# A fourth slot for the stacked operands of attention, a bf16 scratch for masked scores, and constants set ahead of GpSimd's loads

## The edit

`SLOTS` goes from 3 to 4: the stacks and the tiles of the maxima get a fourth slot, the fills of `qe` and `ke` grow by a third, group 3 is loaded right after group 2 instead of into a freed slot, and the schedule `LOAD` queues each later load by the end of the group four before it, not three (still not before its data are stored). `masked_scores` is bf16. GpSimd's four constants and the cast of `identb` move from behind its loads of group 0 to in front of them.

```diff
-SLOTS = 3
+SLOTS = 4
...
-    masked_scores = sb("masked_scores", [P, MASKED_BUFS, CH])
+    masked_scores = sb("masked_scores", [P, MASKED_BUFS, CH], BF16)
...
                 if TURN_MAXIMA[s] == (0, 1):
                     load(2)
+                if TURN_MAXIMA[s] == (1, 0):
+                    load(3)
...
-
-        pool.wait_ge(m["q_filled"], 1)
-        for c in range(NCH):
-
-            pool.wait_ge(first_stored[c], FIRST_STORED)
-            load_half(pool, 0, 1, upper_in[c], slice(c, c + 1))
-            if c == 0:
-                projected["thirds_left"]()
         nc.gpsimd.memset(zeros[:], 0.0).then_inc(zero_set, 1)
         nc.gpsimd.memset(no_token[:, 0:ROW - 1], 0.0).then_inc(row_set, 1)
         nc.gpsimd.memset(no_token[:, ROW - 1:ROW].bitcast(I32), B * T).then_inc(row_set, 1)
         nc.gpsimd.memset(power[:], -0.5).then_inc(power_set, 1)
         nc.gpsimd.tensor_copy(identb[:], ident[:]).then_inc(identb_set, 1)
+
+
+        pool.wait_ge(m["q_filled"], 1)
+        for c in range(NCH):
+
+            pool.wait_ge(first_stored[c], FIRST_STORED)
+            load_half(pool, 0, 1, upper_in[c], slice(c, c + 1))
+            if c == 0:
+                projected["thirds_left"]()
```

More of the change, by code:

```diff
@@ L759, in scale_outputs @@
             ).then_inc(scaled, 1)
+        nc.gpsimd.memset(zeros[:], 0.0).then_inc(zero_set, 1)
+        nc.gpsimd.memset(no_token[:, 0:ROW - 1], 0.0).then_inc(row_set, 1)
+        nc.gpsimd.memset(no_token[:, ROW - 1:ROW].bitcast(I32), B * T).then_inc(row_set, 1)
+        nc.gpsimd.memset(power[:], -0.5).then_inc(power_set, 1)
+        nc.gpsimd.tensor_copy(identb[:], ident[:]).then_inc(identb_set, 1)
         pool.wait_ge(m["q_filled"], 1)
@@ L768, in _ @@
                 projected["thirds_left"]()
[L769 to L773, removed]
         pool.wait_ge(zero_set, 1)
```

## The computation

```python
q = query @ wq + query @ Aq @ Bq * LORA_SCALE      # k, v likewise
q, k = apply_rope(q, sin, cos), apply_rope(k, sin, cos)
scores = jnp.einsum('bhqd,bhkd->bhqk', q, k) / jnp.sqrt(jnp.float32(dh))
scores = jnp.where(causal[None, None], jnp.float32(-1000000000.0), scores)
attn = jax.nn.softmax(scores, axis=-1)
out = jnp.einsum('bhqk,bhkd->bhqd', attn, v)
...
x = _layernorm(x + attention_1(x))
x = x + _msa(_layernorm(x, ln1_w, ln1_b), w_qkv, w_proj)    # 16 heads, no mask
x = x + _moe_mlp(_layernorm(x, ln2_w, ln2_b), gate_w, gate_b, w1, w2)
x = _layernorm(...)
```

## Where the time went without the edit

| what | us |
|---|---|
| median of three | 822.25 |
| the profiled execution, and its span | 824.7, 822.9 |
| TensorE / VectorE / ScalarE / GpSimd busy | 685.8 / 616.6 / 491.7 / 248.7 |
| last `rest` of the projections on VectorE, next free after `maxima` is primed | 39.3, 40.3 |
| first `masked_scores` on VectorE | 48.22 |
| scores of step 0 on TensorE | 75.84 |
| `ke<-parts_k`, issue to landing, min / median / max | 4.3 / 5.5 / 6.7 |
| fill of `ke` on GpSimd, of `qe` on VectorE | 5.21 at 4.17, 2.62 at 1.51 |
| granted TensorE clock, 150-160 / 160-170 / 170-180 | 1.00 / 0.83 / 1.00 |
| granted TensorE clock, 180-190 / 190-200 / 200-210 | 1.00 / 0.83 / 1.00 |

### One profiled run, no edit

How to read it: one execution, slowest core, us unless ns; L and a number is a source line. 1 busy time by engine, 2 the same in 40 slices (tenths; PEclk the granted TensorE clock), 3 DMA queues, 4 the chain that set the end, 5 groups by cost and what they waited for, 6 DMA issues and landing times. The chain is left out here.

```text
span 822.9 us, 15442 instructions
## 1 busy us (share of the span) xinstructions
PE 685.8 (83%) x5342; PEld 258.4 (31%) x5343; DVE 616.6 (75%) x1516; ACT 491.7 (60%) x660; POOL 248.7 (30%) x529
## 2 busy tenths in 40 slices
PE   6635988888878888888999999999999999640994
PEld 3301332232323322222332222222222221440984
DVE  4868887877846788988789999999999960430564
ACT  1501676666638765666887777777777789300441
POOL 4631233223475422227410000000000000255586
PEclk9955999999969998999999999999999999855998
DMA  5432601211201220210030201011010000523120
GB/s 127 111 84 87 198 23 38 60 21 41 57 4 47 91 59 1 56 54 10 2 114 24 54 6 45 16 28 34 18 43 1 2 2 1 159 72 117 54 85 23
DMA packets 35832, 42.59 MB, mean 52 GB/s; under 512 B 8807, under 2 KB 25752, under 8 KB 35760
## 3 DMA queue, kind: packets, MB, share of 16 engines
q1 hardware_dynamic: 32848, 36.82, 16.4%
q0 software_dynamic: 2304, 3.75, 1.4%
q10 hardware_dynamic: 608, 1.07, 0.6%
HBM read 28.74 MB, written 12.93 MB: 51 GB/s over the span
## 5 line engine op out<-in xcount | busy, mean ns | idle before, releaser
L984 ACT ACTIVATE probs<-st 128x1024 f32<-128x1024 f32 x448 | 393.1, 930 | 135.6 <-PE st L842 133.1
L1098 DVE TENSOR_REDUCE maxima<-mx 128x1 f32<-128x512 f32 x624 | 394.5, 683 | 27.3 <-PE mx L825 24.3
L859 PE MATMUL po<-probs,vt 128*9 128x512 f32 (+3 forms) x1792 | 218.3, 560 | 4.6 <-POOL probs L717 4.3
L825 PE MATMUL mx<-km,qm 64*128 64x512 bf16 (+3 forms) x840 | 158.4, 368 | 46.7 <-DVE maxima L1098 28.9
L842 PE MATMUL st<-qm,km 64*128 64x512 bf16 (+3 forms) x896 | 161.5, 360 | 1.5 <-DVE maxima L1094 0.9
L842 PE MATMUL st<-qe,ke 64*128 64x512 bf16 (+3 forms) x896 | 161.4, 360 | 0.0
L825 PEld LDWEIGHTS mx<-km,qm 64*128 64x128 bf16 x840 | 47.8, 93 | 250.8 <-issue 133.4
L1094 DVE CUSTOM_DVE_ANT_0 masked_scores<-mask,mx 128x256 f32<-128x256 f32 (+3 forms) x216 | 96.4, 488 | 33.5 <-PE mx L825 32.7
L698 POOL TENSOR_TENSOR msplit<-negmax,zeros 128x16 bf16<-128x16 f32 x32 | 7.1, 221 | 277.2 <-DVE negmax L1103 277.2
L717 POOL TENSOR_SCALAR_AFFINE_SELECT probs<-probs 128x256 f32<-128x256 f32 x128 | 50.8, 409 | 101.1 <-ACT probs L984 100.6
L842 PEld LDWEIGHTS st<-qm,km 64*128 64x128 bf16 x896 | 45.9, 95 | 40.7 <-ACT probs L984 18.5
(11 more groups left out here) (186 smaller groups left out, 630.1 us busy)
## 6 DMA issues: line engine op xcount, KB each, us to landing
qm<-parts_q SPq DMA_DIRECT2D x60, 96.0 KB
km<-parts_k SPq DMA_DIRECT2D x60, 96.0 KB
w<-in_L_ffn_w SPq DMA_DIRECT2D x8, 512.0 KB, 7.8
qe<-mparts SPq DMA_DIRECT2D x192, 2.0 KB
slots<-no_token SPq DMA_DIRECT2D x1, 2955.5 KB, 14.6
moe_taken<-slots SPq DMA_DIRECT2D x23, 128.5 KB, 2.1
qm<-parts_q SPq DMA_DIRECT2D x30, 64.0 KB
km<-parts_k SPq DMA_DIRECT2D x30, 64.0 KB
```

The lines of the kernel that those rows point to most:

```text
L825: nc.tensor.matmul(bank(key)[:, 0:w], qm[rows, n % SLOTS, qb // QPC, pair, qb % QPC * P:qb % QPC * P + P], km[rows, n % SLOTS, pair, ck * ...
L859: mm = nc.tensor.matmul(po[VW * j:VW * j + VD, q0:CH], vt[:, b, kb, H // 2 * half + PAIRS * g + pair, :], probs[:, (2 * s + pair) % PROBS, ...
L984: nc.scalar.activation(probs[:, (2 * s + pair) % PROBS, :, 0:w], st[pair][:, :, 0:w], ACT.Exp).then_inc(exp_done, 1)
L1098: nc.vector.tensor_reduce(to, scores, X, ALU.max).then_inc(taken(key)[0], 1)
```

## Forecast, written ahead of the run

TensorE was the engine to follow, in program order with VectorE's maxima close behind and GpSimd's queue gating its start. 822.25 - 3 (opening) - 6 (groups) = 813.3 us; predicted 813.5, 808.5 to 820 in 8 cases of 10.

## Timing with the edit

The edit saved 1.1% of the run time.

The kernel takes 812.32 us, the median of four (812.21 to 813.53), against 821.89 us of before in its comparison (four, 819.97 to 823.46): ratio 0.9888, 95% interval 0.9864 to 0.9911. The profiled execution took 813.53 us with a span of 811.7 us.

A forecast was written before the change was run, and what follows sets the result against it.

The forecast's parts named there:

- the opening: Start of the attention: identity cast ahead of GpSimd's load issues, first chunk's maxima 7 us earlier, net gain about 3 us.
- Main cause: loads queued one group earlier: First layer's groups: TensorE's 6.9 us of load waits vanish, part returns as maxima waits, some clock returns; together about 6 us.
- The scratch and the longer fills: Costs: longer fills lie early, before their engines' idle time; bf16 scratch's operation is paced by its PSUM input; counted zero.
- The strongest way to the other side: Second chunk's loads land later than the median, removed waits all return as waits for the maxima; kernel stays at 822 us.

## Review

### Why the prediction was right, and where its steps missed

The forecast was 813.5 us, from 822.25 less 3 us in the opening and 6 us at the groups; measured were 812.32 us, against 821.89 of before in the same comparison. The main cause is the time at which the groups' loads are queued: with everything else kept and only the loads put back to their old steps, the kernel took 818.68 us (816.47 to 822.13, against 812.21 to 813.53), so 6.4 us of the 9.6 were lost. What the forecast said, step by step:

- **Main cause: loads queued one group earlier.** The forecast was that TensorE's five waits for a group's last load, 6.9 us in all, vanish, that part comes back as waits for VectorE's maxima and some clock is regained, 6 us net. The cause holds, and its size was right or somewhat small. With the constants put back behind GpSimd's loads, so that only slot, loads and scratch are new, the kernel took 813.82 us against 821.66, 7.8 us less. With four slots but the loads queued at the old steps it took 818.68 us, 6.4 us more than the whole change, and the five waits were back. What came back as waits for the maxima was nearly nothing, 28.9 us before and 29.4 after, and the clock gave as expected: where the clock had not fallen behind the wait (group 3's, 1.31 us) the kernel gained 1.4 us, and where it had (1.48 and 1.71 us for groups 4 and 5) it gained 2.6 us each. Another 1.9 us of the profile's gain fall in group 4, without any such wait, at a clock of 0.93 instead of 0.86; profiles of kernels with late loads show both clocks there, so it is not shown that the loads brought it. Four of five waits went; that of group 8 stayed at 2.04 us, since its load is bound by a store and not by a slot, which the schedule would have told.
- **The opening.** The forecast was that the first chunk starts 7 us earlier, that the second waits for its last load until about 52.3 us, and that 3 us are left. The trace has 6.9 us, 52.53 us and 2.63 us. But the 3 us compare unlike rows: TensorE began the second chunk at 54.06 us before, and 55.28 is its second unit, so TensorE's own start moved by 1.5 us (to 52.53), where the forecast's load time gives 1.8. VectorE, which was still busy with the first chunk, took the second's first maximum at 55.27 us before and at 53.15 after, 2.1 us earlier. The last 0.5 us came elsewhere: GpSimd split the first chunk's maxima while TensorE stood still, and 0.59 us of idle time that VectorE had at 57.5 us before are gone. In the times the step was worth about 1.5 us with four slots (813.82 to 812.32, ranges that just overlap). With three slots the constants alone gave nothing measurable (822.03 against 821.66, interval of the ratio 0.9972 to 1.0024), though the thirty times of the three kernels with moved constants and late loads have a median of 820.0 against 821.5 for the 37 of before. By the times, the term of 3 us was about twice too large; since the start of an opening moves by a microsecond or more from one execution to the next with the arrival of the input, single profiles cannot decide it. A small slip did no harm: a load issued at 33.4 us and 5.5 us on its way is there at 38.9 us and not at 39.5, both before VectorE is free.
- **Not foreseen: the price of the extra load.** The load of group 3 now stands on SyncE's queue ahead of the six transfers that carry group 1's second maxima. SyncE issued these from 107.63 us, though they were ready at 102.1, and TensorE waited 2.03 us for them. With that load queued behind them the wait was gone. The time was 811.86 us, only 0.5 us less and within the ranges. In its profile the lead of 3.1 us at group 3 shrinks to 1.3 at group 4, which ran at a clock of 0.86 and not 0.93; whether that is chance is not shown.
- **The scratch and the longer fills.** Counted as zero. The operation takes 488 ns in the mean with either type, over 216 of them. The forecast's reason, that the operation is paced by its input in PSUM, is not told apart from others by any run. "VectorE: DVE Perf Modes" of the Trainium skill, in "What auto-detection actually checks", has the engine take its mode of two packed elements if every tensor is 16-bit; mask and scores stay f32 here, so by that rule a bf16 output alone changes no rate, and the trace agrees, 96.4 us busy before and after. The fill of `ke` grew from 5.21 to 6.91 us and ended at 11.1 us, long before GpSimd's next work at 23 us. But VectorE's copy `wk_rot` runs until that fill ends: it ended at 9.46 us in all three profiles with the short fill, and at 11.17 or 11.18 in all four with the long one. After the whole change TensorE had other work to wait for there. In the kernel with the loads late, whose inputs came earlier, it waited 1.25 us for `wk_rot`, so the longer fill is not always free.

The sum came out within 1.2 us in part by luck: the opening was taken too large, and the gain at the groups came out at 6.4 to 7.8 us and not 6. The strongest way to the other side, loads later than the median and every removed wait returned, did not happen: the second chunk's last load was used 5.3 us after its issue, with 5.5 assumed.

Open: two kernels with the constants moved and the loads late came out at 818.68 us (four slots, bf16 scratch) and 822.03 us (three slots, f32 scratch), and one in between with three slots and the bf16 scratch at 819.48. The ranges overlap widely, no duration in the profiles accounts for the difference, and whether a small part of the gain lies in the scratch or in places in memory is not settled. At group 4 the two profiles with the f32 scratch have a mean clock of 0.86 and four of the five with the bf16 scratch 0.90 or more, which is too few to tell.

### What to carry to other kernels

A short wait for a late transfer can cost more than its length, so look at the granted clock just behind it before taking it as the price, and in more than one profile, since the clock does not fall each time. When another buffer moves a bulk load forward, look at what small, urgent transfers it passes on the issuing engine's queue, and put it behind them. A gain read at one place of one profile is worth only what the scatter of that place allows; many runs of each part of the change tell it.

### What the hardware showed that was not expected

- Waits of only 1.48 and 1.71 us on TensorE, between stretches where it was busy, were followed by about 3.4 us at 1.2 GHz, and one of 1.31 us was not. It is no matter of length alone. Over the seven profiles, all six waits of 1.96 us and more for a load of `ke` in the groups were followed by such a fall. Of the four of 1.25 us and less none was. Of those between 1.29 and 1.74 us five were (1.29, 1.30, 1.48, 1.51, 1.71) and eight were not (1.31, 1.34, 1.42, 1.44, 1.56, 1.59, 1.66, 1.74). The wait of 1.30 us, for group 8 before, was followed by a granted clock of 0.76 and 0.56 over 305 to 310 and 310 to 315 us, which is some 6.8 us at the lower level. "TensorE: Matmul & The Clock Gate" of the Trainium skill describes in "HAM oscillation — how this bites in real kernels" a kernel whose waits for a DMA, about 3 to 5 us each, drop TensorE's clock behind them. The traces here agree that such a wait can do it, and show it for shorter ones.
- Kernels whose loads came late scattered more than those whose loads came early: 37 executions of before lie within 817.6 and 826.1 us, thirty with late loads and moved constants within 814.5 and 823.3, and thirteen with early loads, of three kernels, within 810.5 and 815.1. There were only four or five executions of each of these three. Among the thirty the time goes with the granted clock: the ten shortest have a mean of 0.933, the ten longest of 0.927. That the falls behind the late loads, which come in some profiles and not in others, make this scatter fits, and is not shown.
- VectorE's copy of 64 columns into `wk_rot` lasted as long as GpSimd's fill of `ke` beside it. It took 1.29 us in the profile of before, begun at 8.17 us, and 4.97 us after the change, begun at 6.20 us, and in both profiles it ended 0.1 us after the fill. Why it does is not shown.
